# Second layer norm: column totals added on VectorE in f32, one product with ones per half

**Trace summary.** One profiled execution on the slowest core, in us unless ns is written; L12 is line 12 of the kernel. 1 busy time (PEld: TensorE's weight loads), 2 busy tenths in 40 slices (PEclk: granted clock), 3 DMA queues, 4 the chain that ended last, 5 costly groups with the idle time before them and its releaser, 6 DMA issues.

```text
span 1856.4 us, 25459 instructions; the slowest of 8 cores (1854.9 to 1856.4 us)
## 1 busy us (share of the span) xinstructions
PE 1832.4 (99%) x9696; PEld 848.8 (46%) x9696; DVE 667.5 (36%) x1000; ACT 379.6 (20%) x479; POOL 75.3 (4%) x124
## 2 busy tenths in 40 slices
PE   5999999999999999999999999999999999999999
PEld 3454454444444444444444444444444444444444
DVE  4030255214555453454243211542443142322411
ACT  3235566322223221221200002100000000000000
POOL 0100111002000000000000010100000000000000
PEclk9999999999999999999999999999999999999999
DMA  7664665545655555544745554644454545445455
GB/s 246 205 202 147 193 188 174 161 137 183 184 162 165 160 158 163 160 151 149 233 155 149 158 193 136 193 151 156 150 157 148 156 151 151 155 148 159 148 152 154
DMA packets 91221, 308.06 MB, mean 166 GB/s; under 512 B 10464, under 2 KB 18912, under 8 KB 89568
## 3 DMA queue, kind: packets, MB, share of 16 engines
q1 hardware_dynamic: 83328, 279.16, 48.6%
q0 software_dynamic: 7776, 27.27, 4.7%
HBM read 285.42 MB, written 12.58 MB: 161 GB/s over the span
## 4 chain that ended last, share of the span: by engine, by line
PE 97%; DVE 1%; DMA 1%; issue 0%; ACT 0%; SPq 0%; DVEq 0%; ACTq 0%
PE pd L409 88%; PE pd L399 6%; DMA ws<-wv 1%; PE lg L358 1%; PE lg L343 0%; PE lg L342 0%; PE po L369 0%; PE pm L377 0%; PE po L332 0%; PE pm L335 0%; PE lg L335 0%; PE lg L332 0%; ACT L472 0%; DVE xbb L555 0%; SPq L255 0%
## 5 line engine op out<-in xcount | busy, mean ns | idle before, releaser
L409 PE MATMUL pd<-act,ws 128*128 128x512 bf16 x5632 | 1231.5, 379 | 0.0
L409 PEld LDWEIGHTS pd<-act,ws 128*128 128x128 bf16 x5632 | 549.0, 98 | 656.6
L409 PE MATMUL pd<-hid,ws 128*128 128x512 bf16 x2048 | 445.9, 379 | 1.0 <-DVE x1A L703 0.7
L409 PEld LDWEIGHTS pd<-hid,ws 128*128 128x128 bf16 x2048 | 199.6, 98 | 242.7 <-issue 3.8
L693 DVE TENSOR_TENSOR hid<-gs,pd 128x512 bf16<-128x512 f32 x128 | 90.7, 709 | 483.2 <-PE pd L409 483.2
L522 ACT ACTIVATE gs<-pd 128x512 f32<-128x512 f32 x128 | 76.4, 597 | 768.7 <-PE pd L409 755.9
L399 PE MATMUL pd<-ws,act 128*128 128x512 bf16 x512 | 112.8, 379 | 5.1 <-DVE act L559 3.6
L703 DVE TENSOR_TENSOR x1B<-x1B,pd 128x512 f32<-128x512 f32 x64 | 43.4, 686 | 152.3 <-PE pd L409 152.3
L703 DVE TENSOR_TENSOR x1A<-x1A,pd 128x512 f32<-128x512 f32 x64 | 44.3, 701 | 113.6 <-PE pd L409 113.6
L399 PEld LDWEIGHTS pd<-ws,act 128*128 128x128 bf16 x512 | 49.7, 98 | 64.7 <-issue 6.2
L617 DVE TENSOR_TENSOR act<-po,rso 128x512 bf16<-128x512 f32 x32 | 34.0, 1063 | 86.5 <-ACT rso L476 86.3
(11 more groups left out here) (95 smaller groups left out, 768.2 us busy)
## 6 DMA issues: line engine op xcount, KB each, us to landing
ws<-wg SPq DMA_DIRECT2D x128, 512.0 KB, 3.5
ws<-wu SPq DMA_DIRECT2D x128, 512.0 KB, 3.5
ws<-wd SPq DMA_DIRECT2D x128, 512.0 KB, 3.5
ws<-wv SPq DMA_DIRECT2D x32, 512.0 KB, 5.1
ws<-wq SPq DMA_DIRECT2D x32, 512.0 KB, 4.5
ws<-wk SPq DMA_DIRECT2D x32, 512.0 KB, 3.6
ws<-wo SPq DMA_DIRECT2D x32, 512.0 KB, 3.8
x1A<-x SPq DMA_DIRECT2D x4, 1024.0 KB, 13.9
```

The source lines that it names most:

```text
L409: ins = e.matmul(bank[:, :], w_slot(w)[:, 128 * c:128 * (c + 1)], rhs, start=(c == 0), stop=(c == NCH - 1))
```

**Starting point.**

| what | value |
|---|---|
| median of 3 runs | 1858.84 us (1857.47 to 1858.95) |
| the profiled execution, its own time | 1857.94 us |
| its span on the slowest core (first to last instruction) | 1856.4 us |
| spans of all cores | 1854.9 to 1856.4 us |
| TensorE busy | 1832.4 us (99% of the span) |
| VectorE busy | 667.5 us (36%) |
| ScalarE busy | 379.6 us (20%) |
| HBM traffic | 161 GB/s over the span |

**Reference program.**

```python
def _layernorm(x, axis=-1, eps=1e-5):
    m = jnp.mean(x, axis=axis, keepdims=True)
    v = jnp.var(x, axis=axis, keepdims=True)
    return (x - m) / jnp.sqrt(v + eps)
...
    x = x + _L0_attn_ref(_layernorm(x, axis=-1), ...)      # ends in out @ Wo.T + bo
    x = x + _L0_ffn_ref(_layernorm(x, axis=-1), ...)
...
    h = silu(x @ w_gate) * (x @ w_up)                      # 8192 wide
    h_sparse = keep the two largest |h| of every four
    return h_sparse @ w_down
```

**Modification.** The cast of each chunk (`xb2`) and the 16 pairs of matmuls per half go. VectorE keeps two running totals in f32 in `acc2` (128x1024: the chunks' sum in the first 512 columns, the sum of the squares in the last 512), with one add for each beside every o block; for the first chunk the add is a copy. The squares are now f32 and come from ScalarE as before. The square of a chunk is added one block later, except for the last one, which follows at once. Then VectorE splits the totals into two bf16 parts, a cast to `hl2[0]` and the rest `acc2 - hl2[0]` in `hl2[1]` (`ln2_split`). TensorE multiplies the two parts of each total with the ones matrix, four matmuls per half, after the second block behind the last o block. The Ln/Exp step moves from lag 1 to lag 2, and the applying from lags 1 to 6 to lags 2 to 7. Of half 0's down blocks, ten and not eight stand behind the o blocks of half 1.

```diff
@@ -47,7 +47,7 @@
     f = [ffn_blocks(hf) for hf in range(2)]
-    return qkv[0] + qkv[1][:-8] + o[0] + qkv[1][-8:] + f[0][:-8] + o[1] + f[0][-8:] + f[1]
+    return qkv[0] + qkv[1][:-8] + o[0] + qkv[1][-8:] + f[0][:-10] + o[1] + f[0][-10:] + f[1]
...
@@ -59,8 +59,8 @@
-LN2_CHUNKS = {0: {1: range(0, 16)}, 1: {1: range(0, 3), 2: range(3, 6), 3: range(6, 9), 4: range(9, 12),
-                                       5: range(12, 14), 6: range(14, 16)}}
+LN2_CHUNKS = {0: {2: range(0, 16)}, 1: {2: range(0, 3), 3: range(3, 6), 4: range(6, 9), 5: range(9, 12),
+                                       6: range(12, 14), 7: range(14, 16)}}
...
@@ -151,12 +151,13 @@
     xsb = [place("xsb%d" % k, 2048, F32, at=at_t + 8192 * k) for k in range(2)]
-    xb2 = [place("xb2%d" % k, 512, BF16, at=at_t + 1024 * k) for k in range(2)]
-    sq2 = [place("sq2%d" % k, 512, BF16, at=at_t + 2048 + 1024 * k) for k in range(2)]
-    m2b = place("m2b", 512, F32, at=at_t + 4096)
-    vrb = place("vrb", 512, F32, at=at_t + 6144)
-    rsb = place("rsb", 512, BF16, at=at_t + 8192)
-    tcb = [place("tcb%d" % k, 512, BF16, at=at_t + 9216 + 1024 * k) for k in range(2)]
+    sq2 = [place("sq2%d" % k, 512, F32, at=at_t + 2048 * k) for k in range(2)]
+    hl2 = [place("hl2%d" % k, 1024, BF16, at=at_t + 2048 * k) for k in range(2)]
+    acc2 = place("acc2", 1024, F32, at=at_t + 4096)
+    m2b = place("m2b", 512, F32, at=at_t + 8192)
+    vrb = place("vrb", 512, F32, at=at_t + 10240)
+    rsb = place("rsb", 512, BF16, at=at_t + 12288)
+    tcb = [place("tcb%d" % k, 512, BF16, at=at_t + 13312 + 1024 * k) for k in range(2)]
     gs = [place("gs%d" % k, 512, F32, at=at_t + 2048 * k) for k in range(2)]
...
@@ -204,7 +205,7 @@
     a_ms, a_log, a_rs, a_ap = sem("att_meansq"), sem("att_log"), sem("att_rstd"), sem("att_applied")
-    l2_x1, l2_xb, l2_sq, l2_mm = sem("ln2_x1"), sem("ln2_cast"), sem("ln2_square"), sem("ln2_sums")
+    l2_x1, l2_sq, l2_add, l2_mm = sem("ln2_x1"), sem("ln2_square"), sem("ln2_added"), sem("ln2_sums")
     l2_m2, l2_var, l2_log, l2_rs = sem("ln2_mean2"), sem("ln2_var"), sem("ln2_log"), sem("ln2_rstd")
...
@@ -336,12 +337,13 @@
-            def ln2_sums(hf, c):
-                e.wait_ge(l2_xb, 16 * hf + c + 1)
-                e.wait_ge(l2_sq, 16 * hf + c + 1)
-                e.matmul(lg[:, 0:512], ones[:, 0:128], xb2[c % 2][:, :], start=(c == 0), stop=(c == NCH - 1))
-                e.matmul(lg[:, 512:1024], ones[:, 0:128], sq2[c % 2][:, :], start=(c == 0), stop=(c == NCH - 1)
-                         ).then_inc(l2_mm, 1)
+            def ln2_sums(hf):
+                e.wait_ge(l2_add, 34 * (hf + 1))
+                for k in range(2):
+                    bank = lg[:, 512 * k:512 * (k + 1)]
+                    e.matmul(bank, ones[:, 0:128], hl2[0][:, 512 * k:512 * (k + 1)], start=True, stop=False)
+                    ins = e.matmul(bank, ones[:, 0:128], hl2[1][:, 512 * k:512 * (k + 1)], start=False, stop=True)
+                ins.then_inc(l2_mm, 1)
...
@@ -419,8 +421,8 @@
                         ln1_sums(b)
-                if n >= 1 and BLOCKS[n - 1][0] == "o":
-                    ln2_sums(BLOCKS[n - 1][1], BLOCKS[n - 1][2])
+                if after_wo(n, 2) is not None:
+                    ln2_sums(after_wo(n, 2))
                 for u, k in parts_at(n, "meansq"):
...
@@ -450,7 +452,7 @@
             def ln2_rstd(hf):
-                e.wait_ge(l2_mm, 16 * (hf + 1))
+                e.wait_ge(l2_mm, hf + 1)
                 e.activation(m2b[:, :], lg[:, 0:512], AF.Square).then_inc(l2_m2, 1)
...
@@ -509,9 +511,9 @@
                     if i >= 2:
-                        e.wait_ge(l2_mm, 16 * hf + i - 1)
-                    e.activation(xb2[i % 2][:, :].rearrange("p (b t) -> p b t", b=4), x1_chunk(hf, i), AF.Copy
-                                 ).then_inc(l2_xb, 1)
+                        e.wait_ge(l2_add, 34 * hf + 2 * (i - 1))
+                    if i < 2 and hf == 1:
+                        e.wait_ge(l2_mm, 1)
                     e.activation(sq2[i % 2][:, :].rearrange("p (b t) -> p b t", b=4), x1_chunk(hf, i), AF.Square
...
@@ -521,8 +523,8 @@
                                  ).then_inc(silu, 1)
-                if after_wo(n, 1) is not None:
-                    ln2_rstd(after_wo(n, 1))
+                if after_wo(n, 2) is not None:
+                    ln2_rstd(after_wo(n, 2))
                 for b in (4, 5, 6, 7):
...
@@ -558,6 +560,32 @@
                                 ALU.mult).then_inc(l1_ap, 1)
+
+
+            def ln2_add(hf, c):
+                acc = acc2[:, 0:512].rearrange("p (b t) -> p b t", b=4)
+                e.wait_ge(l2_x1, 16 * hf + c + 1)
+                if c == 0:
+                    e.tensor_copy(acc, x1_chunk(hf, c)).then_inc(l2_add, 1)
+                else:
+                    e.wait_ge(l2_add, 34 * hf + 2 * c)
+                    e.tensor_tensor(acc, acc, x1_chunk(hf, c), ALU.add).then_inc(l2_add, 1)
+
+            def ln2_add_square(hf, c):
+                acc = acc2[:, 512:1024]
+                e.wait_ge(l2_sq, 16 * hf + c + 1)
+                if c == 0:
+                    e.tensor_copy(acc, sq2[c % 2][:, :]).then_inc(l2_add, 1)
+                else:
+                    e.wait_ge(l2_add, 34 * hf + 2 * c)
+                    e.tensor_tensor(acc, acc, sq2[c % 2][:, :], ALU.add).then_inc(l2_add, 1)
+
+            def ln2_split(hf):
+
+                e.wait_ge(l2_add, 34 * hf + 32)
+                e.tensor_copy(hl2[0][:, :], acc2[:, :]).then_inc(l2_add, 1)
+                e.wait_ge(l2_add, 34 * hf + 33)
+                e.tensor_tensor(hl2[1][:, :], acc2[:, :], hl2[0][:, :], ALU.subtract).then_inc(l2_add, 1)
...
@@ -685,6 +713,12 @@
                                            ).then_inc(l2_x1, 1)
+                    if i >= 1:
+                        ln2_add_square(hf, i - 1)
+                    ln2_add(hf, i)
+                    if i == NCH - 1:
+                        ln2_add_square(hf, i)
+                        ln2_split(hf)
                 if kind == "u":
...
@@ -703,7 +737,7 @@
                                     ).then_inc(yad, 1)
-                for lag in range(1, 7):
+                for lag in range(2, 8):
                     half = after_wo(n, lag)
```

**Effect.** New time over old: 0.9937, so faster.

The change takes 1847.29 us (median of 6 executions, 1846.9 to 1847.68), against 1858.84 for the kernel before in the same comparison. The ratio is 0.9937, with a 95% interval of 0.9926 to 0.9948. Forecast were 1846.2 us, 1844.5 to 1849.5, and faster. Compared once more later, the change took 1847.20 against 1859.14 (0.9937, 0.9924 to 0.995). In some executions of a kernel the cores of one die or of both run at a lower clock and take 4% to 21% longer; medians and ratios here leave these out.

The account below looks back on a forecast made before the run. TensorE was taken to bound the kernel: 1857.94 - 13.8 (matmuls removed) + 1.7 (matmuls added) + 0.1 (wait) = 1845.9 us. As the median lay above the profiled execution, 1846.2 was forecast, range 1844.5 to 1849.5.

Parts of the forecast that it names:

- What bounds the kernel, and the price of a slot: TensorE bounds the kernel; each 512-column matmul of the second norm's sums costs 0.216 us on its path.
- the sum: Whole kernel: 13.8 us of matmuls go, 1.7 come, net -12.1; with 0.1 for a wait, 1857.94 becomes 1845.9.
- Cover 1: VectorE beside each o block: two adds of 0.70 us fit, 2.45 needed of a block's 3.453; costs 0.
- bound of 1.06: Upper bound in us for one VectorE add beside the o blocks, from the permuted f32 form's row.
- three steps of 0.1: VectorE per o block: about 0.1 us for each of three semaphore steps, 0.3 in all.
- Cover 2: Behind the last o block: VectorE's totals ready after 5.3 us, TensorE comes at 6.4; 1.1 to spare, no wait.
- Cover 3: Half 0: norm applied at +20.9 us, before the first gate block takes chunk 15 at +24.1; costs nothing.
- Cover 4: Half 1: applying takes 25.4 us; eight down blocks left behind the group give 30.8, over 5 in hand.
- narrow place: Half 1: VectorE's emptying of the fifth down block has 0.4 us in hand; put at 0 to 0.5, taken 0.1.
- B: TensorE waits at the group for VectorE's totals, delay reaching half 1's bank emptyings; near 1849 us, chance 0.08.
- C: The o blocks keep their 3.88 us because weights come no faster; 1860 us, chance 0.02.
- D: VectorE becomes the bound of the o stretch, from adds of 1.2 us; with 1.5 us adds 1868, chance 0.03.

Follow-up runs that it names:

- e6: The kernel before without 15 of the 16 matmuls of the mean in each half, the mean left wrong; 1853.12 us, ratio 0.9969.
- e3: The change with each of the two VectorE adds beside an o block done once more into an unread buffer; 1846.99 us, ratio 0.9934.
- e2: The change with the group of four matmuls one block behind the last o block instead of two; 1851.09 us, ratio 0.9955.
- e1: The change with eight, not ten, down blocks of half 0 behind the o blocks of half 1; 1848.49 us, ratio 0.9941.
- e4: The change with three extra VectorE adds, five in all, beside each o block; 1863.01 us, ratio 1.0021.
- e7: The change plus first-norm totals of blocks 4 to 7 on VectorE, sums two blocks later, blocks 6 and 7 starting later; 1846.13 us, ratio 0.993.
- e8: As e7, with the first norm's sums five blocks behind the squares, the apply six, blocks 6 and 7 two blocks later each; 1841.53 us, ratio 0.9905.

**Why the prediction was right, point by point.**

- **What bounds the kernel, and the price of a slot.** Right. 64 slots went and 8 came. 12.2 us were measured behind the first emptying, 11.6 and 11.9 between the medians of the two comparisons, against 12.1 in the sum. e6 gives the slot's price by itself.
- **Cover 1, the adds.** Taken 0.70 us, measured 0.68 and 0.69. The bound of 1.06 from the permuted form (L617) was no guide, since these operands lie in order. The estimate of 0.69 from the Trainium skill, VectorE: DVE Perf Modes, section on the TRN2 errata, was the nearer. VectorE is busy 2.14 us per o block, not 2.45, since of the three steps of 0.1 only the one in front of the dependent add is there. Idle are 1.31. e3 shows that four adds still fit.
- **Cover 2, the closing chain.** 4.88 us, not 5.3, for the same reason. Cast 0.69 and subtraction 1.23, as taken. No wait. e2 shows that one block less would have cost 3.8.
- **Cover 3, half 0.** The last multiplication ends at 440.94, 20.85 behind the group's end (420.09), against 20.9; the gate block starts at 440.81 and doesn't wait.
- **Cover 4, half 1.** 25.5 us from the group to the end of the applying, against 25.4. The 1.3 us that eight blocks would cost were 1.25 to 1.4 in e1. (Its terms as written, 20.7 + 3.2 against 25.4, give 1.5. They count to the weight load, where e1 has 1.44; the matmul starts 0.2 later.) In the narrow place the fifth emptying behind the group ends at 1169.82, and the block that wants its bank is at 1149.82 + 20.72 = 1170.54: 0.7 in hand, not 0.4. The 0.1 that I took for it did not come.
- **The rivals.** B did not come: the chain was faster than taken. C is ruled out by e6 and by the 3.45 us spacing. D did not come, but its mechanism exists. Its point was put at adds of 1.2 us, 3.45 a block. e4 reached 3.86 and was slower than before. Its place was wrong: the o blocks don't stretch, the lateness gathers behind three banks and is paid at the sums, with the clock on top.
- **The total.** 1847.3 against 1846.2. The step at fault is the last one, from the profiled execution to the median. I placed the result only 0.3 over a sum of 1845.9, where the median of before was 0.9 over its profiled execution. Median against median, 1858.84 - 12.0 is 1846.8, and 0.5 of the miss remains. The start differs between executions and cores by more than that, and the metric takes the slowest core. In the last comparison the median core had a span of 1856.0 us before and 1843.9 now, 12.1 less, as the sum says. In three of ten executions of before, the slowest core was less than 1 us behind the median of its eight; the profiled one is of this kind (1856.4 against 1855.75). In all eleven of the change it was 1.4 us or more behind. So 1857.94 was a low base to start from. In the profiled execution of the change, core 0 came to its first o block at 361.0 and core 5 at 359.3. The windows of the two cores tell why, first core 0, then core 5:

```profile
26.00:30.00 4.00, 4.00 (x35) 3.17 (x34) 1.23 (x1) 0.46 (x1) 0.00 (x0) 0.57 1.04 355
```

```profile
26.00:30.00 4.00, 4.00 (x44) 2.79 (x43) 2.01 (x3) 0.67 (x2) 0.00 (x0) 1.00 1.01 353
```

Core 0's two waits for the first weights `wv` in front of this window add up to 4.5 us, and its clock then was at the lower level for part of four microseconds; core 5 waited for 2.0 and kept its clock. A core that is 1.2 us or more behind the median also comes in seven of those ten executions of before. The traced one is in e6, whose start is that of before: core 4 waited for 2.5 and 2.1 us, its clock was 0.80 and 0.77 in the two windows of 4 us from 24 us on, and its first o block was emptied at 361.6, the others' at 358.8 to 360.0. So it doesn't take the change to make one. That all eleven of the change have one may be chance; no run settles it.

**What to carry to other kernels.**

Sums over a long axis that TensorE takes as products with ones cost full slots of the engine that bounds. If another engine has room beside them (here VectorE was idle for 3.1 of 3.9 us), add the chunks there first and multiply once. Then find every place where TensorE now comes to wait for that engine, and count the cover in blocks. Here the margin was 1.5 us with two blocks and -2.0 with one.

In these runs a wait of the saturated TensorE was lost but for 0.2 us (e1, e2, e3), and the longer ones cost more than their length, since the clock fell behind them (e4, e7). Moving a step two blocks later cost nothing where its result wasn't wanted, and it was worth 4.6 us from e7 to e8.

**What the runs showed of the hardware.**

- The granted clock after a wait. TensorE waited 2.0 us in e2 and its clock stayed at 1.00. It waited 3.05 in e7 and had 0.50 for 4.6 us, and 5.94 in e4 with 0.55 over the next 4.0 us and 1.00 again behind them, with TensorE busy throughout. The start of the change's core 0 shows the same without any edit. The Trainium skill, TensorE: Matmul & The Clock Gate, section What's actually happening, says that the default state is throttled and that activity releases it. The rows of e4 agree: 0.55 behind the wait, 1.00 after four microseconds of matmuls.
- VectorE instructions with no dependence start 0.08 us before the end of the last one (1142.53 + 0.75 against 1143.20), and the one that waits for its forerunner's result 0.10 behind it (1144.59 + 0.69 against 1145.38). So a dependence costs 0.18 us here.
- In a full stream a matmul starts 0.22 us behind its weight load (1148.95 and 1149.17 after). Behind a wait it starts 0.03 behind it (1149.68 and 1149.71 in e2), so 0.19 us of a wait come back.
- A reduction over 16 chunks with a stride of 128 elements takes 3.66 to 3.74 us for 2048 columns, the same in f32 and bf16. In order, 1024 columns in groups of 32 took 1.22 (L582 before, from PSUM). An estimate of twice that is 2.4 for 2048, so the strided form costs half as much again. Whether the stride alone does it was not separated from the group's length and the source.
